# A recurrent layer: the last output's sums opened in the last group, and batch 1's norm among the first x tiles

## The edit

For the last batch, the six products of tiles 0 to 5 of each output block have times of their own: blocks 0, 1 and 2 at steps 54.5, 57 and 60 of the batch, block 3 at 65.6; the products of tiles 6 and 7 of all four come at 68 to 71. The blocks' banks are pf, pb, px and src[2], and the last two gated tiles are turned in src[0] and src[1]. The x rows of blocks 0 and 1 are loaded into sp. In the prologue batch 1's norm has its loads, statistics and scaling after those of batch 0 and its transposes at steps -74, -73.5, -66 and -58, in src banks; the x projection of batch 0 no longer waits for it. Four factors are loaded before the first x weights (then one every 8 steps), and three of the seven factor sums stand before the first taps, two among the taps, two after xdbl.

```diff
 def norm_at(b, j):
-    return (-96 if b == 0 else -24 - PERIOD if b == 1 else 38.75 - 2 * PERIOD) + 0.56 * j
+    if b == 1:
+        return (-74, -73.5, -66, -58)[j] - PERIOD
+    return (-96 if b == 0 else 38.75 - 2 * PERIOD) + .56 * j
+def norm_ahead(b):
+    return 11 if b == 1 else 0
+def norm_load_at(b, j):
+    return -90.5 - PERIOD + .1 * j if b == 1 else norm_at(b, j) + NORM_LOAD[j]
+LAST_OUT = ((54.5, 57, 60, 65.6), (68, 69, 70, 71))
+def last_y_back_at(i):
+    return PERIOD + (1.45, 1.5)[i % PAIR]
+FACTOR_LOAD = (-98.8, -98.7, -98.6, -98.5, -74, -66, -58, -50)
+FACTOR_ADD = (-86.2, -86.1, -86, -60.5, -52.5, -14.2, -14.1)
...
+        def turn_bank(b, j):
+            return src[j % 3] if b == 1 else pb
         def out_bank(b, j):
-            return pb if final(b) and j % 2 else px
+            return (pf, pb, px, src[2])[j] if final(b) else px
+        def y_bank(b, i):
+            return src[i % PAIR] if final(b) and i >= DT - PAIR else px
+        def residual(b, j):
+            return sp[j] if final(b) and j < 2 else side[j % 2]
...
                             e.wait_ge(n_tap.sem, n_tap.upto(b, (TAPS - 1) * DT))
-                            if b == 0:
-                                e.wait_ge(n_xnt.sem, n_xnt.upto(1, TT))
...
-                        if now == slot(out_at(j) + 0.48 * i):
-                            if i == 0:
-                                if final(b):
+                        if now == (slot(LAST_OUT[i // (DT - PAIR)][j] + .25 * (i % (DT - PAIR))) if final(b) else slot(out_at(j) + 0.48 * i)):
+                            if final(b):
+                                if i == 0:
+                                    if j == 0:
+                                        e.wait_ge(n_abs.sem, n_abs.upto(b, DT))
+                                    elif j == 1:
+                                        e.wait_ge(n_sz.sem, n_sz.upto(b, DT))
+                                    elif j == 2:
+                                        e.wait_ge(n_o.sem, n_o.upto(b, 0))
+                                    else:
+                                        e.wait_ge(n_scan, PAIR * STEPS)
+                                        e.wait_ge(n_cd, PAIR * dves(STEPS))
+                                    e.wait_ge(n_g.sem, n_g.upto(b, DT - PAIR))
+                                elif i == DT - PAIR:
                                     e.wait_ge(n_g.sem, n_g.upto(b, DT))
...
-                    if now == slot((-28, -26, -13, -11, -9, -7, -5)[r - 1]):
+                    if now == slot(FACTOR_ADD[r - 1]):
...
-                    if now == slot(-68 + 4 * r):
+                    if now == slot(FACTOR_LOAD[r]):
```

More of the change, by code:

```diff
@@ L286, in program @@
         n_sum = count("n_sum", TT)
+        n_last = [sem(f"n_last{i}") for i in range(2)]
         n_store = [count(f"n_store{i}", TT // 2, 16) for i in range(2)]
@@ L326, in due @@
                 at = now - b * PERIOD * PARTS
-                if BEGIN * PARTS <= at < (PERIOD + END) * PARTS:
+                if (BEGIN - PERIOD) * PARTS <= at < (PERIOD + END) * PARTS:
                     norm(b, at)
@@ L358, in norm @@
                         e.wait_ge(n_norm.sem, n_norm.upto(b, j + 1))
-                        if j > 0:
+                        if b == 1 and j == 3:
+                            e.wait_ge(n_xnt.sem, n_xnt.upto(b, 1))
+                        elif b != 1 and j > 0:
                             e.wait_ge(n_xnt.sem, n_xnt.upto(b, j))
                         elif b == 1:
-                            e.wait_ge(n_tap.sem, n_tap.upto(0, (TAPS - 1) * DT))
+                            e.wait_ge(p_hcopy, DT)
                         elif b > 1:
@@ L365, in norm @@
                         for k in range(KT):
-                            mm = e.transpose(pb[:, k * P:(k + 1) * P], x_in[j][:, k * P:(k + 1) * P], ident[:, :])
+                            mm = e.transpose(turn_bank(b, j)[:, k * P:(k + 1) * P], x_in[j][:, k * P:(k + 1) * P], ident[:, :])
                         mm.then_inc(n_xturn.sem, 1)
@@ L448, in back @@
                 for i in range(DT):
-                    if now == slot(y_back_at(i)):
+                    if now == slot(last_y_back_at(i) if final(b) and i >= DT - PAIR else y_back_at(i)):
                         q = b * GROUPS + i // PAIR + 1
                         e.wait_ge(n_yts.sem, n_yts.upto(b, i + 1))
-                        if i % PAIR == 0:
+                        if y_bank(b, i) is not px:
+                            e.wait_ge(n_scan, PAIR * STEPS)
+                            e.wait_ge(n_cd, PAIR * dves(STEPS))
+                        elif i % PAIR == 0:
                             e.wait_ge(n_gf.sem, min(ffns(q - 1), BATCH * TT))
@@ L457, in back @@
                         for j in range(TT):
-                            mm = e.transpose(px[:, j * P:(j + 1) * P], yts[:, i % PAIR, j, :], ident[:, :])
+                            mm = e.transpose(y_bank(b, i)[:, j * P:(j + 1) * P], yts[:, i % PAIR, j, :], ident[:, :])
                         mm.then_inc(n_yturn.sem, 1)
@@ L483, in back @@
                     for i in range(DT):
-                        if now == slot(out_at(j) + 0.48 * i):
-                            if i == 0:
-                                if final(b):
+                        if now == (slot(LAST_OUT[i // (DT - PAIR)][j] + .25 * (i % (DT - PAIR))) if final(b) else slot(out_at(j) + 0.48 * i)):
[8 more added lines that the diff above has]
+                                    else:
+                                        e.wait_ge(n_scan, PAIR * STEPS)
+                                        e.wait_ge(n_cd, PAIR * dves(STEPS))
+                                    e.wait_ge(n_g.sem, n_g.upto(b, DT - PAIR))
+                                elif i == DT - PAIR:
                                     e.wait_ge(n_g.sem, n_g.upto(b, DT))
[L488 to L491, removed]
+                            elif i == 0:
+                                e.wait_ge(n_g.sem, n_g.upto(b + 1, 2 * j))
                                 if b == 0 and j == 0:
@@ L536, in norm @@
                 for j in range(TT):
-                    if now == slot(norm_at(b, 0) + NORM_APPLY[j]):
+                    if now == slot(norm_at(b, 0) + NORM_APPLY[j] - norm_ahead(b)):
                         e.wait_ge(n_shift.sem, n_shift.upto(b, 1))
@@ L546, in norm @@
                         e.copy(xnt[b % 2][:, :, j * P:(j + 1) * P],
-                               pb[:, :].rearrange("p (k b) -> p k b", k=KT)).then_inc(n_xnt.sem, 1)
+                               turn_bank(b, j)[:, :].rearrange("p (k b) -> p k b", k=KT)).then_inc(n_xnt.sem, 1)
             def silu(b, now, part):
@@ L689, in norm @@
             def norm(b, now):
-                if now == slot(norm_at(b, 0) - 2):
+                if now == slot(norm_at(b, 0) - 2 - norm_ahead(b)):
                     e.wait_ge(n_stat.sem, n_stat.upto(b, 3 * TT))
@@ L714, in back @@
                         e.wait_ge(n_o.sem, n_o.upto(b, j + 1))
-                        e.wait_ge(n_side[j % 2].sem, n_side[j % 2].upto(b, j // 2 + 1))
-                        e.tensor_tensor(side[j % 2][:, :], side[j % 2][:, :], gf[:, (b * TT + j) % GF, :],
+                        if final(b) and j < 2:
+                            e.wait_ge(n_last[j], 16)
+                        else:
+                            e.wait_ge(n_side[j % 2].sem, n_side[j % 2].upto(b, 1 if final(b) else j // 2 + 1))
+                        e.tensor_tensor(residual(b, j)[:, :], residual(b, j)[:, :], gf[:, (b * TT + j) % GF, :],
                                         ALU.add).then_inc(n_sum.sem, 1)
@@ L768, in norm @@
                 for j in range(TT):
-                    first = norm_at(b, j) + NORM_STAT[j]
+                    first = norm_at(b, 0) + .56 * j + NORM_STAT[j] - norm_ahead(b)
                     if now == slot(first):
@@ L780, in norm @@
                         e.tensor_scalar(mv[:, j, 1:2], mv[:, j, 1:2], EPS, None, ALU.add).then_inc(n_stat.sem, 1)
-                if now == slot(norm_at(b, 0) - 1.7):
+                if now == slot(norm_at(b, 0) - 1.7 - norm_ahead(b)):
                     e.wait_ge(n_rstd.sem, n_rstd.upto(b, 1))
@@ L806, in back @@
                 for i in range(DT):
-                    if now == slot(y_back_at(i) + 1.15):
+                    if now == slot((last_y_back_at(i) if final(b) and i >= DT - PAIR else y_back_at(i)) + 1.15):
                         e.wait_ge(n_yturn.sem, n_yturn.upto(b, i + 1))
                         e.wait_ge(n_sz.sem, n_sz.upto(b, i + 1))
-                        e.tensor_tensor(ug[:, ring(b, i), :], px[:, :], sz[:, sz_slot(b * GROUPS + i // PAIR, i), :],
+                        e.tensor_tensor(ug[:, ring(b, i), :], y_bank(b, i)[:, :], sz[:, sz_slot(b * GROUPS + i // PAIR, i), :],
                                         ALU.mult).then_inc(n_g.sem, 1)
@@ L861, in norm @@
                 for j in range(TT):
```

(14 more changed lines are left out.)

## What the kernel has to compute

```
xn = layernorm(x)
xi, z = split(xn @ W_in.T)                       # 1024 channels each
u = silu(causal_conv4(xi) + conv_b)
dt, B, C = split(u @ W_x.T)                      # 32, 16 and 16 wide
delta = softplus(dt @ W_dt.T + dt_bias)
state_t = state_(t-1) * exp(delta_t * A) + delta_t * u_t * B_t     # 16 states a channel
y = (sum_n state_t[n] * C_t[n] + D * u) * silu(z)
s = (y @ H) @ W_out.T                            # H: Hadamard, 1024 x 1024, scaled
g = silu(xn @ (sum_r factors[r]) / sqrt(8) + bias)
out = x + s * g
```

## Where the time went without the edit

| | before |
|---|---|
| time, median of 3 | 3816.34 us (3810.27 to 3817.29) |
| time of the profiled execution | 3813.31 us |
| its span | 3811.2 us |
| busy: PE, DVE, ACT, POOL | 82%, 95%, 65%, 94% |
| chain that ended last | POOL 37%, issue 29%, DVE 18%, PE 7%, ACT 6%, DMA 2% |
| first scan starts | 107.94 us |
| first tap product of batch 0 on DVE | 31.95 us |
| DMA from 0 to 20 us, from 40 to 60 us | 215 GB/s, 403 GB/s |
| PE busy from 3720 to 3740, 3740 to 3760, 3760 to 3780 us | 11.98, 14.51, 10.96 us |

### One profiled run, no edit

One profiled execution on the slowest core, in us unless ns is written; L12 is line 12 of the kernel. 1 busy time (PEld: TensorE's weight loads), 2 busy tenths in 40 slices (PEclk: granted clock), 3 DMA queues, 4 the chain that ended last, 5 costly groups with the idle time before them and its releaser, 6 DMA issues.

```text
span 3811.2 us, 45522 instructions
## 1 busy us (share of the span) xinstructions
PE 3112.4 (82%) x13840; PEld 1898.4 (50%) x13840; DVE 3616.5 (95%) x4264; ACT 2478.8 (65%) x3680; POOL 3567.6 (94%) x1708
## 2 busy tenths in 40 slices
PE   5778888888887888888887888888888888887776
PEld 2445555445454455445555455555455445554444
DVE  3889999999999999999999999999999999999996
ACT  3566666666766666666666766766666666766663
POOL 3979999999999999999999999999999999999996
PEclk8888999999999999999899999989999999999888
DMA  4544555555555555555555555565555566565553
GB/s 170 159 153 160 178 180 178 177 184 190 169 185 176 177 187 174 184 178 178 174 185 186 166 185 180 179 187 171 180 185 177 177 185 186 169 184 174 169 176 116
DMA packets 362932, 669.54 MB, mean 176 GB/s; under 512 B 40864, under 2 KB 41248, under 8 KB 361408
## 3 DMA queue, kind: packets, MB, share of 16 engines
q1 hardware_dynamic: 362688, 666.63, 55.0%
HBM read 648.64 MB, written 17.83 MB: 175 GB/s over the span
## 4 chain that ended last, share of the span: by engine, by line
POOL 37%; issue 29%; DVE 18%; PE 7%; ACT 6%; DMA 2%; SPq 0%; POOLq 0%; DVEq 0%; ACTq 0%
POOL dbu L679 22%; POOL hp L686 10%; DVE src L756 6%; DVE hp L756 4%; DVE chd L765 3%; POOL delta L702 3%; DVE ug L796 2%; DMA c_rep<-bc_dram 2%; ACT src L533 2%; POOL ug L711 2%; PE px L494 1%; PE pf L407 1%; PE yt L347 1%; PE pf L382 1%; PE pb L366 1%
## 5 line engine op out<-in xcount | busy, mean ns | idle before, releaser
L679 POOL TENSOR_TENSOR dbu<-ug,b_rep 128x1024 f32<-128x1024 f32 x1024 | 2403.4, 2363 | 113.7 <-DVE hp L756 93.7
L533 ACT ACTIVATE src<-delta,a_sb 128x512 f32<-128x512 f32 x2048 | 1370.0, 686 | 1062.3 <-DVE chd L765 872.0
L756 DVE TENSOR_TENSOR_SCAN src<-src,dbu 128x512 f32<-128x512 f32 x1408 | 1649.1, 1208 | 61.5 <-ACT src L533 54.0
L347 PEld LDWEIGHTS yt<-ident,chd 128*128 128x128 f32 x5632 | 730.8, 151 | 402.9 <-issue 319.8
L347 PE MATMUL yt<-ident,chd 128*128 128x128 f32 x5632 | 867.6, 290 | 48.4 <-DVE chd L765 48.4
L765 DVE TENSOR_TENSOR chd<-src,c_rep 128x512 f32<-128x512 f32 x1408 | 903.5, 671 | 0.2 <-PE yt L347 0.2
L756 DVE TENSOR_TENSOR_SCAN hp<-src,dbu 128x512 f32<-128x512 f32 x640 | 757.1, 1203 | 25.1 <-ACT src L533 25.1
L347 PE MATMUL yt<-ident,hp 128*128 128x128 f32 x2560 | 442.6, 301 | 387.3 <-POOL hp L686 387.0
L686 POOL TENSOR_TENSOR hp<-hp,c_rep 128x1024 f32<-128x1024 f32 x320 | 754.9, 2359 | 0.0
L347 PEld LDWEIGHTS yt<-ident,hp 128*128 128x128 f32 x2560 | 327.1, 154 | 427.8 <-POOL hp L686 427.1
L494 PE MATMUL px<-wc_sb,ug 128*128 128x512 f32 x992 | 513.6, 622 | 24.0 <-DVE ug L810 23.9
(11 more groups left out here) (81 smaller groups left out, 2173.3 us busy)
## 6 DMA issues: line engine op xcount, KB each, us to landing
b_rep<-bc_dram SPq DMA_DIRECT2D x1024, 256.0 KB, 3.5
c_rep<-bc_dram SPq DMA_DIRECT2D x1024, 256.0 KB, 3.7
w_xt<-in_w_in SPq DMA_DIRECT2D x128, 256.0 KB, 4.3
w_zt<-in_w_in SPq DMA_DIRECT2D x128, 256.0 KB, 4.2
side<-in_x SPq DMA_DIRECT2D x64, 256.0 KB, 3.8
out<-side SPq DMA_DIRECT2D x64, 256.0 KB, 3.8
sp<-in_x SPq DMA_DIRECT2D x32, 256.0 KB, 4.1
du<-in_x SPq DMA_DIRECT2D x32, 256.0 KB, 4.4
```

The lines of the kernel that those rows point to most:

```text
L347: mm = e.matmul(yt[i][:, j, :], data[:, m % 3, i, j * P:(j + 1) * P], ident[:, :], is_transpose=True, start=False, stop=k % NS == NS - 1 a ...
L533: e.activation(src[q % 3][:, :], delta[:, tile % 4, :], ACT.Exp, bias=0.0, scale=a).then_inc(n_decay, 1)
L679: e.tensor_tensor(dbu[:, k % 3, :, :], ug[:, s:s + PAIR, :], b_rep[k % 3][:, None, :].broadcast_to([P, PAIR, TOK]), ALU.mult).then_inc(n_d ...
L756: e.tensor_tensor_scan(to, src[q % 3][:, :], dbu[:, k % 3, i, :], 0.0, ALU.mult, ALU.add).then_inc(n_scan, 1)
```

## Expected

The prediction took DVE's scans and POOL's products to bound the long middle and PE the end. Its terms, 15.6 + 1 - 1 + 11 + 4 = 30.6 us saved, gave 3786 us, range 3779 to 3797.

## On the chip

New time over old: 0.991, so faster.

| | before | after |
|---|---|---|
| time, median | 3813.76 us (3810.27 to 3817.29) | 3779.03 us (3778.23 to 3781.07) |
| ratio, 95% interval | | 0.991 (0.9894 to 0.9925) |
| span of the profiled execution | 3811.2 us | 3776.4 us |
| first scan starts | 107.94 us | 95.45 us |
| first of the last two gated tiles is turned (transposed on PE) from | 3776.01 us | 3758.65 us |

The span is 34.8 us shorter, in three pieces: 12.5 us before the first scan, 17.4 us after the last step (counted from the first turn), and 4.9 us in between (3668.1 to 3663.2 us), where the diff moves nothing but the openings and two loads of x rows for the last batch.

What follows compares the result with a forecast made beforehand.

Steps and rivals of the forecast that it cites:

- The tail: After the last gated tile, PE has 14 tiles of output products left instead of 32, taking 15.6 us off.
- an earlier start: At the end, the fourth output opens before the last gated tile, saving about 1 us more.
- A price of 1 us in the last group for the opened sums: The 15.7 us of products put into the last group mostly fit PE's gaps; 1 us allowed as cost.
- Batch 1's norm out of the chain: In the prologue, batch 0's projection follows its last silu without the 16.2 us wait for batch 1's norm; net 11 us.
- the 6 us: In the prologue, batch 1's loads queued behind four factors and three factor adds put the first taps 6 us later.
- a chain that goes on at about its old pace: Prologue tile chain of 3.82 us: two more adds and four copies cost about as much as the lost weight stalls.
- GpSimd's products beside fewer adds: Ahead of the first scan, POOL's two products taking 7.7 us beside five DVE adds speed up with two left; 4 us.
- Nothing from the middle: The diff touches only the two ends of the time-setting chain, so the long middle adds no saving.
- The strongest way to the slower side: Opened sums delay PE's last group, 5.2 us each of three; batch 0's taps slip over 30 us: 3825 us; slower 0.02.

Runs made afterwards that it cites:

- the extra products: Changed kernel with nine extra, unread products on PE between batch 0's last x tile and its projection; 3779.05 us, ratio 0.9913.

## Looking back

### Why the prediction was right, and where its steps missed

The forecast was 3786 us, within 3779 to 3797, from a sum of 30.6 us off 3816.34 us; measured were 3779.03 us, 34.7 us less than the 3813.76 of before, a median that itself lies 2.6 us under the one that the forecast started from. That is inside the range by 0.03 us, less than the scatter of the executions: the direction and the two places of the saving were right, the landing inside was luck. The main cause of the outcome is the tail: 18 of 32 tile products of the last batch's output stand in the last group now, and the stretch behind the last step takes 17.7 us for 35.2. With that part of the change alone the kernel took 3793.7 us where the one before took 3812.9. The second cause is the prologue, where batch 1's norm no longer stands between the last silu of batch 0 and its projection: the first scan starts at 95.4 us for 107.9; with the prologue's part alone the kernel took 10.3 us less. In the profiled executions the terms are 17.4 us for the tail, 7.3 for xdbl earlier, 5.2 for GpSimd's products behind it and 4.9 for the middle, 34.8 in all.

- **The tail, forecast 15.6 us for the products moved and 1 us for an earlier start: right, a little small.** The products moved gave 15.5 us (27.7 less 12.2). The earlier start gave 1.9: the two last gated tiles are turned in two banks in a row, and the fourth output's first six tiles run while DVE still gates.
- **A price of 1 us in the last group for the opened sums: there was none.** From the scan that starts at 3718.6 us to the first turn of the last two gated tiles it was 57.4 us before, and 57.4 us after (from the scan at 3701.2). With the third opening put behind the last step the kernel took 3785.0 us, 5.9 more, and the 5.15 us of its products stood whole in the tail.
- **Batch 1's norm out of the chain, forecast 11 us: mis-sized, 7.3 us** (xdbl, which the projection gives, at 81.66 us for 88.99). The forecast took a wait of 16.2 us between the last silu and the projection as gained, less 6 us by which the first taps would start later, behind batch 1's loads and three factor adds. That makes 10.2, not 11, and the 6 us are the step that failed: the first tap moved from 31.95 to 42.22 us, 10.3 us. Three adds at the forecast's own 2.55 us are already 7.7; two of them took 3.24 us, and the first began at 33.47 us, after the norm's statistics had waited for their loads until 27.25. With all seven adds behind xdbl the first tap was at 35.3 us, and xdbl at 73.90. The other half of the step, a chain that goes on at about its old pace, held: 33.5 us from first tap to last silu for 34.5.
- **GpSimd's products beside fewer adds, forecast 4 us: right in mechanism, 5.2 us, from rows read in part wrongly.** The forecast had two products in 7.7 us, from 97.70 to 105.43 us, beside five adds. The timelines show three products in that time (3.31, 3.31 and 1.27 us) beside two adds, and a fourth of 2.35 us ahead of them beside a third add: 10.1 us in all. With the seven adds cut to one column in the kernel before, the four products took 5.0 us and the kernel 7.5 us less, though no wait had changed. With all seven adds behind xdbl, five of them beside the products, they took 12.2. The Trainium skill, GPSIMD Engine Reference, section 1 (Specifications), says that GpSimd's SBUF interfaces are shared with VectorE, with contention for VectorE instructions that have two SBUF inputs or run in a two-port mode. The traces agree: the adds have two such inputs, and each side slows the other (an add took 2.28 or 3.24 us, a product 1.25 or 3.31).
- **The adds moved ahead bring next to nothing in all**: what they spare GpSimd they cost the taps. With all of them back behind xdbl the time was 3781.4 us (3778.4 to 3785.4; the changed kernel 3778.2 to 3781.1), and the first scan came 1.4 us later. The forecast booked the cost with the norm and the gain with GpSimd's products, and did not see that they cancel.
- **Nothing from the middle, forecast 0: the profiled execution showed 4.9 us.** Nearly all of it, 4.2, lies between the first scan and the norm of batch 3, where PE's clock is up or down while PE holds the scans up (one x tile took 6.02 or 3.67 us). Over eight traces that stretch is about 386 us where the granted clock was 0.68 to 0.73 at that place and about 382 us where it was 0.99 or 1.00, and kernels with the very same prologue fall on both sides, so it isn't made by what the diff orders there. The two parts alone brought 19.2 and 10.3 us, 29.5 together, for 34.7 of the whole. By the profiled spans the gap is 4.2 us: 2.4 of a low clock in the tail of the prologue's part alone, 1.4 of first scans that came a little later in the two, and 4.8 of this stretch, of which the following stretch, up to the last norm, gave back 4.4. What makes a kernel fall on one side was not found: the changed kernel's four executions lie close together (3778.2 to 3781.1), but those of the last batch's part alone lie 10 us apart and those with two outputs opened 8 us, so it isn't shown whether the kernel or the single execution decides.

The strongest way to the slower side did not come: the opened sums held up nothing, and the taps were 10 us late, not 30.

### What to carry to other kernels

Sums over tiles that are ready early can be opened as soon as there are free banks: what is left behind the last step is only what needs the last tiles, and PE's gaps in the last stage took the rest for nothing here. Work moved off the critical chain has to be followed to where it lands: large two-input adds on DVE cost the chain they stand in and cost POOL's work beside them, so here no place for them was free. A few us in a span of thousands that turn up where the change does nothing should be looked for in the granted clock, over several kernels, before they are counted to its credit.

### What the runs showed of the hardware

An add of 128x2048 on DVE took 2.28 us alone and a product of 128x512 on POOL 1.25 us alone (2.50 for two). Where they met, they went by turns: the one that began second ended about its own full length after the other had ended. In the kernel before, a product that began at 97.61 us, 1.06 us into an add that ended at 99.80, ended at 100.92 (3.31 us), and the next add, begun at 99.83, ended at 103.07 (3.24 us). In the changed kernel an add begun at 58.21 us, as POOL's product before it ended, kept its 2.28 us, and the product begun at 58.32 took 3.29. So with adds in a chain beside them each of the products but the first took 3.3 us. The scans, whose first input lies in PSUM, left POOL's 128x1024 products at 2.36 us, which is what one took with DVE idle.

The projection's 16 passes took 5.85 us at a granted clock of 0.62 after PE had stood idle for 8.6 us, and 3.65 us at 1.00 with PE kept busy before them. The Trainium skill, TensorE: Matmul & The Clock Gate, section What's actually happening, says that the throttled clock is the default and that activity releases it. The two traces agree. The whole time did not follow: 3779.05 us for 3779.03. The first scan came 2.25 us earlier, and 1.6 us of that went again up to the last scan, 4.1 us lost up to the norm of batch 3, where the clock was low (0.72), and most of it regained behind it. Whether the extra products brought that low stretch about is not shown.
